# A two-expert-layer and recurrence kernel: three routing groups in place of five, expert tiles listed unit by unit, and recurrence steps placed one by one

## What was changed

Five things change together.

1. The first layer's routing groups are 5, 3, 8 units (FIRST), so 27 + 19 + 39 = 85 tiles in place of 99. Within a group the tiles are listed in stages (STEP: after every unit, every two units, every unit): a tile comes in the list as soon as the rows ranked so far fill it, and each unit knows after which tile its rows are complete (`needed`). Its gather, and so its recurrence, waits for those tiles alone. The list is made on VectorE by `head` (once a group) and `entry` (once a stage) in place of `slots` and `experts`; the sync engine reads the tile's place from it before each load and each store. Loads and stores share one DRAM buffer.
2. Steps of the recurrence are no longer tied to four places of a beat; the plan puts each where its state is ready, at one of up to a dozen places between pairs of matmuls, and tanh, square, turn copies and weight copies on ScalarE are ordered accordingly. The plan may take second-layer tiles before first-layer tiles are exhausted.
3. The router's weights are loaded first, on the sync engine; the turns of Wi, Wh and expert_proj go through the hidden-layer banks, in beats of their own (`turn_proj`, `keep_proj`). expert_proj comes in two halves.
4. The first group's turns rotate over three PSUM banks (`bank`).
5. A pause (a GpSimd memset of 600 columns) is put into the plan where indirect DMAs come in bursts. Before there was none (REST = 0).

```diff
-FIRST = [2, 2, 3, 4, 5]
-MIDDLE = [1, 1, 1, 1, 1, 1, 1, 1, 2, 1, 1, 3, 1]
-SECOND = [2, 2, 1, 3, 3, 1, 2, 1, 1]
+FIRST = [5, 3, 8]
+STEP = [1, 2, 1]
+MIDDLE = [1, 1, 1, 1, 1, 1, 1, 1, 1, 1, 1, 2, 1, 1, 1]
+SECOND = [3, 3, 1, 3, 2, 2, 1, 1]
...
-REST = 0
+REST = 600
...
+    def needed(self, u):
+
+        return next(n for n in self.ends if n >= (u + 1 - self.u0) * UR) + E - 1
...
+def banked(n):
+
+    return (n % 3, n - 2) if n <= FIRST[0] else (0, n)
...
+                while REST and order and t < T and drained > start + PR["burst"]:
+                    pool_order.insert(-1, ("rest",))
+                    start += REST / 900
...
-        while t < T and len(b.steps) < BEAT and ev.get(("bias", t // UNIT), 1e9) <= pe + 0.3:
-            b.steps.append(t)
-            t += 1
...
+                if state is not None and (limit is None or state <= max(pe, limit) + PR["near"]):
+                    ev["mm", t] = matmuls(2, 16, state)
+                    b.at_place[place] = t
...
+            def row_of(g):
+                r, k = tiles[g]
+                at = entry_at[r.index] + k
+                return nc.values_load(list1_i[0:1, at:at + 1], engines=[mybir.EngineType.SP], min_val=0, max_val=(r.S - 1) * P,
...
-                    sp.dma_start(xs_sb[:, g % RING, 0:D], xs1_dram[r.index][k * P:(k + 1) * P, :]).then_inc(s_load[g % RING], 16)
+                    sp.dma_start(xs_sb[:, g % RING, 0:D], xy1_dram[r.index][bass.ds(at, P), :]).then_inc(s_load[g % RING], 16)
...
+            sp.dma_start(rw_raw[:, :], router_w).then_inc(s_router, 16)
...
-                        put_landed(pool, max(g for g in tiles_of[r.index] if g % RING == i)) if any(
-                            g % RING == i for g in tiles_of[r.index]) else None
+                        done = [g for g in tiles_of[r.index] if g % RING == i and tiles[g][1] < r.needed(u)]
+                        if done:
+                            put_landed(pool, done[-1])
...
+            def entry(r, s):
+
+                lo, hi = r.window(s)
+                n, a = hi - lo, stage_at[r.index] + s
+                at = slice(entry_at[r.index] + lo, entry_at[r.index] + hi)
+                v, x = inside[:, 0:n, :], passed[:, 0:n, :]
+                link(dve.tensor_tensor(v, kio[:, lo:hi].unsqueeze(2).to_broadcast([P, n, E + 1]),
+                                       begin1[:, a:a + 1, :].to_broadcast([P, n, E + 1]), ALU.is_ge))
...
+                dve.tensor_scalar(list1_i[:, at], list1_f[:, at], float(P), None, ALU.mult).then_inc(s_list1[r.index], 1)
...
                 if now is not None:
-                    product1(now, 1)
+                    product1(now, 2)
+                    step_at("b1")
+                    product1(now, 3)
```

More of the change, by code:

```diff
@@ L58, in __init__, with window, stage_of @@
         self.last = second and u0 + nu == NU
+        if not second:
+            step = STEP[index] * UR
+            self.ends = list(range(step, self.J, step)) + [self.J]
+    def window(self, s):
+        return (self.ends[s - 1] if s else 0), self.ends[s] + E - 1
+    def stage_of(self, k):
+        return next(s for s, n in enumerate(self.ends) if k < n or n == self.J)
+    def needed(self, u):
+        return next(n for n in self.ends if n >= (u + 1 - self.u0) * UR) + E - 1
 class Middle:
@@ L71, in __init__, with slots, side @@
     def __init__(self, at):
-        self.at, self.tile, self.steps, self.turns, self.pe, self.dve = at, None, [], [], [], []
+        self.at, self.tile, self.steps = at, None, []
+        self.turns, self.late = [], False
+        self.pe, self.tail, self.front, self.dve, self.proj = [], [], [], [], []
+        self.warm = 0
+        self.quick, self.by_dve, self.at_place, self.until = False, False, {}, {}
+    def slots(self):
+        return [None, self.turns[0]] if self.late else (self.turns + [None, None])[:2]
+    def side(self):
+        return self.front + self.dve
 def lay_out():
@@ L131, in deciding @@
         out += [("logits", r, n[-1]), ("pick", r), ("rank", r)]
-        return out + ([("place", r), ("list", r, 0), ("list", r, 1)] if r.second else [("slots", r, 0), ("slots", r, 1), ("experts", r)])
+        out.append(("place", r))
+        return out + ([("list", r, 0), ("list", r, 1)] if r.second else [("head", r)] + [("entry", r, s) for s in range(len(r.ends))])
     def normalising(r):
@@ L147, in plan @@
     beats, pool_order, sp_items, order = [], [], [], []
[L148 to L152, removed]
+    pool_wait, pool_free, drained = [], 0.0, 0.0
+    jobs = [[None, [("proj", i) for i in range(E + 1)]]] + [[r, work(r)] for r in first for work in (deciding, normalising)]
+    pe, dve, act, t = 5.0, 6.0, 5.2, 0
+    arrive = first_in()[1]
+    ev = {({"rows": "in", "proj": "pr", "zero": "clean", "fc": "fc"}[what[0]],) + what[1:]: at for what, at in arrive.items()}
+    ev["weights",] = 5.2
     scattered, gathered = {}, {}
@@ L294, in candidate, with evacuated @@
             if a is not None and (t >= T or ahead > PR["hold"]):
-                return (None, at2), max(a, free) + 3.6
-        return None, None
+                two = (None, at2), max(a, free) + 3.6
+        if two is not None and (one is None or two[1] <= pe + PR["load"]):
+            return two
+        return one or (None, None)
+    def evacuated(n):
+        n = banked(n)[1] - 2
+        return None if n < -1 else ("weights",) if n < 0 else turns_of[n]
     def matmuls(n, columns, need):
@@ L312, in play, with issue, here, passes @@
     def play(b, last, after):
-        nonlocal dve, act
-        now, n = b.tile, len(b.steps)
-        quick = n > 0
+        nonlocal dve, act, pe, t
+        now = b.tile
         products = [p for p in b.pe if p[0] != "rank"]
         alone = now is None and last is None
+        slots = b.slots()
+        need, issued, todo, tanhs = [0.0], [], [], [0]
         def on_pe():
[L320 to L325, removed]
+            def issue(place, s):
+                yield ("h", s - 1) if s else None, ("bias", s // UNIT) if s % UNIT == 0 else None
+                ev["mm", s] = matmuls(2, 16, need[0])
+                b.at_place[place] = s
+                issued.append(s)
+            def here(place, *keys):
+                if alone and place in FORCED and b.steps:
+                    yield from issue(place, b.steps.pop(0))
+                elif b.quick and not alone:
+                    yield "place", place, keys
+            def passes(place, n, columns, keys, result=None):
+                yield from here(place, *keys)
+                yield keys
+                at = matmuls(n, columns, need[0])
+                if result:
+                    ev[result] = at
+            def turn(place, p):
                 k = turns_of.index(p)
@@ L334, in split @@
+                return passes(place, 4, 128, (src, evacuated(k + 1)), ("tr", p))
+            def split(place, p, half):
                 if p[0] == "logits":
[L335 to L341, removed]
+                    return passes(place, 4, 8, (("turn", p[1], p[2]), lg_after[p[1].index]), p if half else None)
+                return passes(place, 4, 128, (("turn2", p[1]), ("h", UNIT * (p[1] - 1) - 1) if p[1] >= 2 else None), p if half else None)
@@ L343, in warm @@
             def warm():
                 matmuls(2, FILL, 0.0)
-            if n > 0:
-                yield from step(0)
+            fill = alone and len(b.steps)
             if after is not None:
-                yield ("load", after), ("xt", after - 1) if after else None
-                ev["tx", after] = matmuls(1, 128, need[0])
+                yield from passes("x", 1, 128, (("load", after), ("xt", after - 1) if after else None), ("tx", after))
+            else:
+                yield from here("x")
@@ L351, in on_pe @@
             if now is not None:
[L352 to L356, removed]
+                yield from passes("a0", 2, 128, (("xt", now), ("wst", now, 0), ("relu", now - 2) if now >= 2 else None))
+                yield from passes("a1", 2, 128, ())
+            if slots[0]:
+                yield from turn("t0", slots[0])
+            elif fill:
@@ L357, in on_pe @@
                 warm()
-            if n > 1:
-                yield from step(1)
             if now is not None:
[L361 to L365, removed]
+                yield from passes("b0", 2, 128, (("wst", now, 1),))
+                yield from passes("b1", 2, 128, (), ("m1", now))
+            else:
+                yield from here("b0")
@@ L366, in on_pe @@
+            for i, p in enumerate(products):
+                yield from split("p%d" % i, p, 0)
+            if fill > 1 and not products:
                 warm()
-            if n > 2:
-                yield from step(2)
             if last is not None:
[L370 to L374, removed]
+                yield from passes("c0", 2, 128, (("sq", last, 0), ("y", last - 1) if last else ("proj", E)))
+                yield from passes("c1", 2, 128, ())
+            else:
```

(51 more changed lines are left out.)

822 lines of the change are left out of this document (507 added, 315 removed).

## The computation

```python
B, T, D, H = 16, 512, 128, 128        # x: (16, 512, 128) float32
E, HD = 8, 512

def ffn(x):                            # top-1 routing over 8 experts
    logits = einsum('btd,ed->bte', x, router_w)
    mask = one_hot(argmax(softmax(logits)), E)
    h = square(relu(einsum('btd,edh->ebth', x, expert_fc)))
    out_e = einsum('ebth,edh->ebtd', h, expert_proj)
    return einsum('ebtd,bte->btd', out_e, mask)

def rnn(x):                            # sequential over 512 time steps
    xi = einsum('btd,hd->bth', x, Wi) + bi
    h = tanh(xi[:, t] + h @ Wh.T + bh) # for t in 0..511, from h = 0
    return all h

x = x + 0.5 * ffn(layernorm(x))
x = x + rnn(layernorm(x))
x = x + 0.5 * ffn(layernorm(x))
```

## Baseline

| | before |
|---|---|
| median of 3 runs | 615.44 us (614.23 to 620.88) |
| profiled execution | 613.54 us |
| its span in the profile | 611.8 us |
| mean granted TensorE clock | 0.983 |
| PE busy | 565.4 us (92%), 4831 instructions |
| DVE busy | 393.3 us (64%) |
| ACT busy | 347.2 us (57%) |
| POOL busy | 310.1 us (51%) |
| steps of the recurrence, first and last start | 119.6 and 527.7 us |

### Profiler output for the unedited kernel

One profiled execution on the slowest core, in us unless ns is written; L12 is line 12 of the kernel. 1 busy time (PEld: TensorE's weight loads), 2 busy tenths in 40 slices (PEclk: granted clock), 3 DMA queues, 4 the chain that ended last, 5 costly groups with the idle time before them and its releaser, 6 DMA issues.

```text
span 611.8 us, 16046 instructions
## 1 busy us (share of the span) xinstructions
PE 565.4 (92%) x4831; PEld 547.7 (90%) x4831; DVE 393.3 (64%) x1418; ACT 347.2 (57%) x1189; POOL 310.1 (51%) x336
## 2 busy tenths in 40 slices
PE   1769999999999999999999999998999999997992
PEld 1759999999999999999999999997899988997992
DVE  3566677877745867878775866657754564574551
ACT  1235665666666666667566666652467534564660
POOL 1535377728735505267501177778733455363552
PEclk9999999999999999999999999999999998898997
DMA  6955663322322213133211253321242114135310
GB/s 201 266 178 195 238 220 100 92 69 70 102 67 70 66 33 114 51 109 112 76 44 36 75 167 101 101 62 52 75 115 66 44 54 122 45 114 140 102 42 2
DMA packets 57954, 60.99 MB, mean 100 GB/s; under 512 B 9463, under 2 KB 45314, under 8 KB 57872
## 3 DMA queue, kind: packets, MB, share of 16 engines
q1 hardware_dynamic: 47840, 38.77, 22.3%
q0 software_dynamic: 9440, 21.06, 10.7%
q10 hardware_dynamic: 592, 0.14, 0.1%
HBM read 28.59 MB, written 31.79 MB: 99 GB/s over the span
## 4 chain that ended last, share of the span: by engine, by line
PE 67%; POOL 10%; issue 8%; DVE 7%; DMA 4%; SPq 2%; ACT 1%; POOLq 0%; ACTq 0%; DVEq 0%
PE yp L1393 22%; PE hp L1380 20%; PE z L1403 9%; PE mT L1298 4%; POOL back L954 4%; PE hp L1408 3%; PE xTp L1371 3%; PE lg L1332 3%; POOL xs_dram L941 3%; DVE pay L1008 2%; PE z L1352 2%; DMA xs_sb<-xs_dram 2%; DMA back<-ys_dram,pos 1%; POOL rstd L916 1%; DMA bias<-in_L_attn_bh_dram 1%
## 5 line engine op out<-in xcount | busy, mean ns | idle before, releaser
L1393 PE MATMUL yp<-projT,s_sb 128*128 x1360 | 218.5, 292 | 1.8 <-ACT s_sb L1232 1.8
L1380 PE MATMUL hp<-xT_sb,w_sb 128*128 128x128 f32 x1360 | 212.9, 287 | 0.5 <-ACT w_sb L1223 0.5
L1380 PEld LDWEIGHTS hp<-xT_sb,w_sb 128*128 128x128 f32 x1360 | 182.9, 198 | 1.0 <-issue 0.7
L1203 ACT ACTIVATE hsT<-z 128x16 f32<-128x16 f32 x512 | 93.7, 183 | 155.0 <-PE z L1403 145.1
L1393 PEld LDWEIGHTS yp<-projT,s_sb 128*128 128x128 f32 x1360 | 177.5, 195 | 2.5 <-issue 2.3
L1100 DVE TENSOR_SCALAR r_sb<-hp 128x512 f32<-128x512 f32 x170 | 117.0, 688 | 76.9 <-PE hp L1380 74.9
L1403 PEld LDWEIGHTS z<-hsT,wT 128*128 128x128 f32 x1024 | 155.7, 192 | 11.0 <-ACT hsT L1203 2.8
L1403 PE MATMUL z<-hsT,wT 128*128 128x16 f32 x1024 | 158.0, 230 | 2.1 <-ACT hsT L1203 2.1
L1232 ACT ACTIVATE s_sb<-r_sb 128x256 f32<-128x256 f32 (+1 forms) x279 | 127.5, 457 | 43.5 <-DVE r_sb L1100 25.2
L1223 ACT ACTIVATE w_sb<-fc_sb 128x256 f32 (+1 forms) x279 | 129.0, 463 | 5.5 <-PE hp L1380 2.3
L960 POOL DMA_INDIRECT out_dram<-y_sb,xs_sb x71 | 70.9, 998 | 81.8 <-DVE y_sb L1107 63.6
(11 more groups left out here) (106 smaller groups left out, 471.2 us busy)
## 6 DMA issues: line engine op xcount, KB each, us to landing
xs_sb<-xs_dram SPq DMA_DIRECT2D x71, 129.0 KB, 2.3
xs_sb<-xs_dram SPq DMA_DIRECT2D x99, 64.0 KB, 2.0
ys_dram<-y_sb SPq DMA_DIRECT2D x99, 64.0 KB
xs_dram<-zeros SPq DMA_DIRECT2D x12, 512.0 KB, 3.7
hsT<-in_L_attn_x_dram SPq DMA_DIRECT2D x16, 256.0 KB
hsT<-n_L_ffn_expert_proj_dram SPq DMA_DIRECT2D x1, 2048.0 KB, 9.5
fc_sb<-in_L_ffn_expert_fc_dram SPq DMA_DIRECT2D x1, 2048.0 KB, 19.4
xs_dram<-pay,pos POOLq DMA_INDIRECT x128, 3.2
```

What stands on the lines that cost most here:

```text
L1203: act.activation(state(t), z_step(t), ACT.Tanh).then_inc(s_h, 1)
L1380: mm = pe.matmul(hp[:, g % 2, h * P:(h + 1) * P], w_sb[:, g % 2, h * P:(h + 1) * P], xT_sb[:, g % 2, :], start=True, stop=True)
L1393: mm = pe.matmul(yp[:, 0:D], s_sb[:, g % 2, h, :], projT[:, bass.ds(offsets[g] + h * D, D)], start=(h == 0), stop=(h == HC - 1))
```

## Expected

The prediction took passes through TensorE to bound the kernel: 615.4 - 26 (tiles) - 14 (late part) + 5 (start) = 580 us. It put the likeliest time at 576 us, since the whole late loss might go, range 558 to 597 us.

## On the chip

Run time went down by 2.9%.

| | before | after |
|---|---|---|
| median of 10 runs | 617.22 us (612.05 to 621.31) | 599.03 us (592.73 to 605.04) |
| ratio after to before | | 0.9705, 95% interval 0.9647 to 0.9763 |
| span in the profile | 611.8 us | 591.6 us |
| PE instructions | 4831 | 4628 |
| first and last step of the recurrence | 119.6, 527.7 us | 125.2, 507.6 us |

The kernel became about 18 us faster, and the forecast was 576 us with a range from 558 to 597 us. The time lies 2 us outside the range.

A forecast was written before the change was run, and what follows sets the result against it.

The forecast's parts named there:

- PE's count of instructions bounds the kernel: From 100 to 200 us TensorE issues 909 instructions, never idle, 0.110 us each: passes through it set the time.
- all on the path: Three first-layer groups in place of five remove 14 tiles of 1.87 us each: 26 us gained, because PE is the path.
- The late part: From 400 to 550 us some 23 us go to fillers, waits and lower clock; 14 us of them come back.
- The start: The first tile waits for 20 scatters in place of 8, 15 us more; other work wins some back, leaving 5 us lost.
- The slower case: First step beyond 125 us, 0.80 us a step, 84 us tail: 617 or 620 us; chance of over 1% slower 0.03.
- the longer lists on VectorE: Longer tile lists on VectorE should hide, since it has room (busy 70 of 100 us); no cost was counted.

## Review

### Why the prediction had the direction right and missed the size

**Outcome and main cause.** The change made the kernel 3% faster, about 18 us (617.2 to 599.0 us, ratio 0.9705). In the profiles TensorE had 34 us less work (14 tiles less are 26 us, 72 fillers less are 8 us) and the late part lost 17 us less; the start lost 5 us more and the middle, from 100 to 400 us, 27 us more. The forecast gain was missed in the middle, and the largest single cause found there is the new pauses on GpSimd. With the pauses alone not executed and all else as in the change, the kernel took 580.6 us, ratio 0.9344, 6.6% faster than before. By the ratios the pauses cost about 22 us, in the profiles 14.5 us, and 10 to 11 us between executions with about the same mean granted clock: a third to a half of what the rest of the change gained.

**PE's count of instructions bounds the kernel: supported, its price only roughly known.** The prediction priced a first-layer tile at 17 instructions of 0.110 us, and 14 fewer tiles at 26 us, all on the path. PE's work did shrink by that. Taking 168 matmul instructions out of 14 tiles of the kernel before, which leaves out part of their hidden layer, gave 14 us, 0.084 us each (0.05 to 0.11 us by the interval). Putting 180 back into the changed kernel cost 9 us by the ratios, 0.05 us each, and 16 us by the medians, 0.09 us each. At 0.05 to 0.09 us the 238 instructions of the 14 tiles are worth 12 to 21 us. So the step "all on the path" was probably too strong, by an amount that the runs leave open.

**The tiles alone would not have paid.** Three groups set in the kernel before, without the listing by unit, made it 5.4% slower (649.0 us): the first step of the recurrence then came at 171.7 us and not at 119.6 us, and 252 fillers ran in place of 100. In the change the first step came at 125.2 us. The old placement of the steps was kept in that run, so what the list by unit is worth by itself was not measured.

**The late part: right in direction, too small.** The prediction took 1156 instructions at 0.110 us off the 150 us from 400 to 550 us, called the remaining 23 us the share of fillers, waits and a low clock, and expected 14 us of them back. But the 100 fillers, all of them after 400 us, are among those 1156 instructions. Without them the kernel before passed 1056 and the changed one 1265, which are 23 us of work more. From 400 us to the end, time that no instruction at 0.110 us accounts for fell from 41.1 to 23.7 us, 17 us back, and the 100 fillers gone from there are another 11 us: 28 us against a forecast of 14. The 28 fillers of the changed kernel all stand in the middle, from 200 to 225 us. That the steps placed where their state is ready and the mixed-in tiles of the second layer did it was not tested by itself.

**The start: right in size.** It expected the first tile 15 us later and 5 us lost after what other work fills. The first product of a tile came 26 us later (68.3 and 42.1 us), the first step 5.6 us later, and the lost time of the first 100 us grew from 34.0 to 38.8 us.

**The slower case.** The prediction named three conditions under which the change would not pay: a first step at 125 us, the old 0.80 us a step, and the old 84 us from the last step to the end. The first and the last came true (125.2 and 84.0 us). The steps took 382.4 us, 0.75 us each, and that alone made the kernel faster; without the pauses they took 368.4 us, 0.72 us each.

**The step that failed: the sum has no term for the middle, and none for the pauses.** The prediction names the 177 pauses on GpSimd nowhere, and it took the longer lists on VectorE to hide, because VectorE has room on average. From 100 to 400 us the lost time of PE rose from 2.8 to 29.4 us. Without the pauses it was 16.5 us, and the whole span was 14.5 us shorter (577.1 and 591.6 us) in the profiles, 12.9 us of it in this middle part. Some 14 us of loss remain without the pauses. Of the changed kernel's loss about 5 us follow one wait behind a list on VectorE, whose lines stand below. The sum of the prediction, 580 us, or 576 us as its likeliest time, lies close to the 580.6 us of the kernel without pauses, but that is partly luck: without the pauses the late part gave back some 15 us more than forecast, and the middle, its 28 fillers counted, lost some 17 us that no term held.

**How the pauses cost: two ways, neither sized for certain.** The first is VectorE. A pause of nearly the same length that writes one column in place of 600 kept the scatters apart but freed VectorE, whose normalising instructions went from 508 to 361 ns in the mean; the kernel took 589.8 us, ratio 0.9614. Against the changed kernel's 0.9705 that is a gain whose intervals overlap. It can be followed at one place: the last two scatters of the third routing group stand behind a root that waits for VectorE. The last scatter starts at 212.1 us with memsets, at 205.7 us with the short pauses and at 205.5 us with none, so the wider spacing of the scatters (1.74 in place of 1.27 us) cost nothing there, and VectorE's lateness of 6 us did.

The second is what is left, 0.9614 against 0.9344, with intervals that do not touch. GpSimd takes its work in order, so each indirect DMA behind a pause comes later, and that is the likely cause; but no single wait in the profiles shows it. The clock is mixed in: near 290 us PE waits 1.7 us for the same VectorE instruction in all three profiles, and afterwards the granted clock falls to 0.50 with the short pauses, to 0.64 and 0.51 with memsets, and stays at 1.00 without pauses. With the short pauses this alone is 47 instructions in 12 us, some 5 us. The Trainium skill, "SBUF — State Buffer", section "Who interferes with whom", says that a VectorE `tensor_scalar` in its two-port mode and a GpSimd operation exclude each other from a shared port pair for a whole instruction. The trace agrees: 341 ns in the median and at most 630 ns without memsets, 499 ns and single ones of 902 ns with them. It does not show in which mode the instruction ran.

**What stays open.** Some 14 us remain lost in the middle even without pauses (16.5 us against 2.8 us). Two waits are seen there in the changed kernel: PE waited 2.3 us for a copy on VectorE behind the list of the third group, which took VectorE about 4.5 us at a stretch; and the last two of that group's 32 scatters stood behind a root that waited 9.1 us. Moving that root behind them brought the last scatter forward from 212.1 to 209.0 us, in a profile whose start had run at a lower clock, but the time, ratio 0.9616 (0.9524 to 0.9708), can't be told from the changed kernel's. Both readings, that VectorE is the next limit and that the wait did not matter, are left.

Making the first group's list behind its normalisation brought its last scatter from 62.4 to 53.0 us; what that is worth stays open too, since a single execution of that kernel, of 586.4 us, can be compared.

These are the lines of that first wait, of VectorE in the changed kernel (start, duration, operation):

```profile
184.42 0.58 DVE L1292 TENSOR_SCALAR rounded<-total 128x64 int32<-128x64 f32 x1
...
185.52 1.24 DVE L1296 TENSOR_TENSOR lower<-lower,fresh 128x72 f32<-128x72 f32 x8
186.79 0.75 DVE L1300 TENSOR_REDUCE within<-lower 128x72 f32<-128x576 f32 x1
...
188.90 0.29 DVE L1355 COPY xT_sb<-xTp 128x128 f32<-128x128 f32 x1
```

and of PE after it, by stretch (the clock is the third number from the end):

```profile
180.00:185.00 5.00, 5.00 (x48) 5.00 (x48) 2.06 (x5) 3.47 (x15) 4.61 (x6) 1.00 0.21 65
185.00:190.00 5.00, 2.71 (x25) 2.65 (x25) 4.66 (x20) 1.64 (x9) 4.56 (x6) 1.00 0.15 45
190.00:195.00 5.00, 5.00 (x32) 5.00 (x32) 1.46 (x4) 2.48 (x11) 4.50 (x7) 0.63 0.21 66
195.00:200.00 5.00, 5.00 (x33) 4.97 (x33) 2.19 (x7) 2.43 (x10) 2.96 (x4) 0.69 0.16 52
```

The copy that the next tile needs stands behind the list, PE issues 25 instructions in 5 us in place of 48, and the granted clock then falls, so that the following 10 us pass 65 instructions, where 91 would go at the full level: the wait is paid a second time, some 3 us (an estimate: 26 instructions at 0.110 us).

### What to carry to other kernels

Give every part of a change a term of its own in the sum, also one described as small: 177 pauses of 0.62 us on an engine that was 51% busy are 110 us in an in-order queue, and they can also slow a neighbour, as the memsets did VectorE. Average room on an engine says little when its work comes in bursts that others wait for: a list of 4.5 us on a VectorE that was 70% busy held PE up. A cut in work on the bound engine is worth its full price only while that engine stays fed; here an instruction taken out or put in was worth 0.05 to 0.09 us and not the 0.110 us of the records. Grouping more coarsely did not pay by itself: with the old order it cost 5%. And compare profiles only at a like clock: a start at 0.50 moved the first tile by 8 to 11 us, as much as the edits were meant to.

### What the runs showed of the hardware

- A stall on TensorE can cost more than its length, but not every time. After 2.3 us of waiting the granted clock was 0.63 and 0.69 in the next two stretches of 5 us, means between the two levels of 1.2 and 2.4 GHz. Near 290 us PE waits 1.7 us for the same VectorE instruction in three profiles: the clock then falls to 0.64 and 0.51 in two stretches of 4 us (changed kernel), to 0.50 for 12 us (short pauses), and stays at 1.00 (no pauses).
- The clock of the start differs between executions of the same start. With PE busy for 21.5 to 25 us of the 25 us from 50 to 75 us, and the same order of work on it, the clock was 0.97, 0.97 and 0.93 in three profiles (changed kernel, short pauses, no pauses) and 0.59, 0.50 and 0.50 in three others (root moved, normalisation ahead of the list, heavier tiles). The first product of a tile came at 68.3, 68.2 and 68.5 us, and at 76.4, 79.5 and 79.3 us. Warm-up matmuls stood in the queue in all six, so they did not secure the clock.
- A granted clock of 1.00 near the start need not be the pace. Near 10 us of the changed kernel eight router instructions (128x8) take 1.72 us at a recorded 1.00, as long as at 0.50 in the profile with the normalisation moved (1.71 us). In the kernel before PE is busy for all of 25 to 30 us at a recorded 1.00 and passes 26 instructions, where it passes 47 from 55 to 60 us.
- A GpSimd memset slows neighbours on VectorE, but unevenly: the normalising instruction went from 341 to 499 ns in the median, while statistics of the same rows stayed at 278 ns in the mean.
